# Attention in half graphs, with copies moved from ScalarE to VectorE and a new order of calls

### What is the reference?

```python
# layer 0, x: (64, 128, 256)
q, k, v = heads(x @ Wq.T + bq), heads(x @ Wk.T + bk), heads(x @ Wv.T + bv)        # 8 heads of 32
attn = softmax(q @ k.T / sqrt(32) + log(clip(adj, 1e-8, None)))
x = layer_norm(x + merge(attn @ v) @ Wo.T + bo, gamma, beta)
# layer 1
p = x @ fc_w.T + fc_b
l = (p @ q_w.T + q_b) + (p @ k_w.T + k_b).T + (1 - adj) * -1e9
x = softmax(where(l >= 0, l, 0.01 * l)) @ p + x
# layer 2
Q, K, V = heads(x @ W_q + b_q), heads(x @ W_k + b_k), heads(x @ W_v + b_v)
s = Q @ K.T / sqrt(32) + (x @ w_g[:D])[:, None] + (x @ w_g[D:])[None, :] + b_g + log(adj + 1e-9)
x = merge(softmax(s) @ V) + x
# layer 3: as layer 1, with W_fc, w_q, w_k
```

### Which lines change?

- The transposed attention is handled by half graph: 4 transposes, a copy of one bank (32 copies of 128x512 in place of 16 of 128x1024), 4 attend products, with all counts by half. A half now holds heads 0 to 3 or 4 to 7 (`slot_of` is gone).
- Scaling x1 by gamma and beta (`scale_x1`) and the third layer's values with their gate columns (`dve_values`, items 4 to 7) are copied by VectorE in place of ScalarE.
- At the start, the adjacency is loaded in two parts (graphs 0 and 1 first), the small constants are loaded by the SyncE queue ahead of the third weight, VectorE clips the adjacency (GpSimd before) and makes the low part of the first x (GpSimd before), the logarithm is taken in two parts, and 15 warming products are issued in place of 6.
- The order of the calls on TensorE, ScalarE, VectorE and GpSimd is new throughout. Unused lists of calls are deleted.

The diff, cut to its core (the remaining order of calls continues in the same manner):

```diff
 
-        def pe_transpose_att(pe, n, j):
+        def pe_transpose_att(pe, n, j, hf):
             g = 2 * n + j
-            pe.wait_ge(scale_half, 2 * g + 2)
-            if g == 2 * ITEMS - 1:
+            pe.wait_ge(scale_half, 2 * g + hf + 1)
+            if g == 2 * ITEMS - 1 and hf == 1:
                 pe.wait_ge(last_scale, 1)
             if j:
-                pe.wait_ge(at_done, g)
-                wait(pe, x1t_done, min(n, PAIRS))
+                pe.wait_ge(at_done, 2 * g - 1 + hf)
+                if hf == 0:
+                    wait(pe, x1t_done, min(n, PAIRS))
             elif n == 0:
                 pe.wait_ge(v_done, 1)
             else:
+                pe.wait_ge(at_done, 2 * g - 1 + hf)
                 wait(pe, vx_done, 2 * (n - MASKED_AFTER + 1))
-            for s in range(H):
-                mm = nc.tensor.transpose(at_banks[:, s // HALF, s % HALF * N:(s % HALF + 1) * N], att[:, j, s, :], ident)
+            for s in range(HALF):
+                mm = nc.tensor.transpose(bank[:, AT0 + hf, s * N:(s + 1) * N], att[:, j, hf * HALF + s, :], ident)
             mm.then_inc(at_ready, 1)
 
-        def pe_attend(pe, n, j):
+        def pe_attend(pe, n, j, hf):
 
             g = 2 * n + j
             pe.wait_ge(v_done, n + 1)
-            pe.wait_ge(at_done, g + 1)
+            pe.wait_ge(at_done, 2 * g + hf + 1)
             if j == 0:
                 wait(pe, res_done, min(n, PAIRS))
                 if n > PAIRS:
...
-                mm = nc.tensor.matmul(attend_bank(n, j)[r * DK:(r + 1) * DK, m * PN + j * N:m * PN + (j + 1) * N],
-                                      V[:, n % 2, j, h * DK:(h + 1) * DK], attT[:, j, slot_of(h), :],
-                                      start=True, stop=True)
+            for r in range(HPT):
+                h = hf * HPT + r
+                mm = nc.tensor.matmul(attend_bank(n, j)[r * DK:(r + 1) * DK, hf * PN + j * N:hf * PN + (j + 1) * N],
+                                      V[:, n % 2, j, h * DK:(h + 1) * DK], attT[:, j, h, :], start=True, stop=True)
             mm.then_inc(pv_ready, 1)
 
         def pe_project_out(pe, n):
...
-            pe_warm(pe, 6)
+            pe_warm(pe, 15)
             pe_keys(pe, 0)
             pe_queries(pe, 0)
             pe_values(pe, 0)
             pe_scores(pe, 0)
             pe_gates(pe, 0)
             pe_row0(pe)
+            pe_transpose_att(pe, 0, 0, 0)
             pe_queries(pe, 1)
+            pe_transpose_att(pe, 0, 0, 1)
             pe_keys(pe, 1)
-            pe_transpose_att(pe, 0, 0)
             pe_values(pe, 1)
-            pe_attend(pe, 0, 0)
-            pe_transpose_att(pe, 0, 1)
+            pe_attend(pe, 0, 0, 0)
+            pe_transpose_att(pe, 0, 1, 0)
+            pe_attend(pe, 0, 0, 1)
             pe_scores(pe, 1)
-            pe_attend(pe, 0, 1)
+            pe_transpose_att(pe, 0, 1, 1)
+            pe_attend(pe, 0, 1, 0)
+            pe_attend(pe, 0, 1, 1)
             pe_gates(pe, 1)
             pe_project_out(pe, 0)
             pe_queries(pe, 2)
+            pe_transpose_att(pe, 1, 0, 0)
+            pe_values(pe, 2)
             pe_keys(pe, 2)
-            pe_transpose_att(pe, 1, 0)
-            pe_values(pe, 2)
             pe_transpose_x1(pe, 0)
-            pe_attend(pe, 1, 0)
-            pe_transpose_att(pe, 1, 1)
+            pe_transpose_att(pe, 1, 0, 1)
+            pe_attend(pe, 1, 0, 0)
+            pe_transpose_att(pe, 1, 1, 0)
+            pe_attend(pe, 1, 0, 1)
+            pe_transpose_att(pe, 1, 1, 1)
             pe_scores(pe, 2)
-            pe_attend(pe, 1, 1)
+            pe_attend(pe, 1, 1, 1)
+            pe_attend(pe, 1, 1, 0)
             pe_masked_values(pe, 0, BOTH)
             pe_project_out(pe, 1)
...
         def act_values(act, n):
             act.wait_ge(v_ready, n + 1)
-            wait(act, pv_ready, 2 * (n - 1))
-            if layer_of(n) == 1:
-                wait(act, edge_done, 2 * pair_of(n))
-                nc.scalar.copy(node_b[:, :, :], bank[:, VB:VB + 2, D:DX])
+            wait(act, pv_ready, 4 * (n - 1))
             nc.scalar.copy(V[:, n % 2, :, :], bank[:, v_bank(n):v_bank(n) + 2, 0:D]).then_inc(v_done, 1)
...
             ins.then_inc(exp_half, 1)
 
-        def act_att(act, n, j):
+        def act_att(act, n, j, hf):
             g = 2 * n + j
-            act.wait_ge(at_ready, g + 1)
-            wait(act, pv_ready, g - 1)
-            nc.scalar.copy(attT[:, j, :, :].rearrange("p (b s) n -> p b (s n)", b=2), at_banks).then_inc(at_done, 1)
+            act.wait_ge(at_ready, 2 * g + hf + 1)
+            wait(act, pv_ready, 2 * (g - 2) + hf + 1)
+            nc.scalar.copy(attT[:, j, hf * HALF:(hf + 1) * HALF, :].rearrange("p s n -> p (s n)"), bank[:, AT0 + hf, :])\
+                .then_inc(at_done, 1)
 
         def act_out(act, n, j):
             g = 2 * n + j
-            act.wait_ge(pv_ready, g + 1)
+            act.wait_ge(pv_ready, 2 * g + 2)
             wait(act, out_ready, 2 * n)
             part = slice(j * N, (j + 1) * N)
             src = bank_e.rearrange("p (m c) -> p m c", m=KT)[:, :, part]
             nc.scalar.copy(oT_hi[:, :, part], src).then_inc(ot_hi, 1)
-
-        def act_scale_x1(act, m):
-
-            act.wait_ge(x1t_ready, m + 1)
-            for k in range(KT):
-                ins = nc.scalar.activation(x1T[:, m, k, :], bank[:, AT0, k * PN:(k + 1) * PN], ACT.Identity,
-                                           bias=bcol[:, B_BETA, k:k + 1], scale=bcol[:, B_GAMMA, k:k + 1])
-            ins.then_inc(x1t_done, 1)
...
-        def act_logs(act, f):
-
-            if f == 0:
+        def act_logs(act, part):
+
+            act.wait_ge(clipped, part + 1)
+            if part == 0:
                 act.wait_ge(const_set, 4)
-                act.wait_ge(clipped, 1)
-                nc.scalar.activation(log_adj[:, 0], adj_clip[:, :, :], ACT.Ln, bias=zero_col[:, :]).then_inc(log_done, 1)
-            else:
-                act.wait_ge(load_adj, 16)
-                nc.scalar.activation(log_adj[:, 1], ADJ[:, :, :], ACT.Ln, bias=eps_col[:, :]).then_inc(log_done, 1)
+            graphs = [slice(0, 2), slice(2, G)][part]
+            nc.scalar.activation(log_adj[:, 0, graphs], adj_clip[:, graphs, :], ACT.Ln, bias=zero_col[:, :])\
+                .then_inc(log_done, 1)
+
+        def act_logs_2(act):
+
+            act.wait_ge(load_adj0, 16)
+            act.wait_ge(load_adj, 16)
+            nc.scalar.activation(log_adj[:, 1], ADJ[:, :, :], ACT.Ln, bias=eps_col[:, :]).then_inc(log2_done, 1)
 
         @block.scalar
         def _(act):
-            act.dma_start(small[:, :], smalls).then_inc(load_small, 16)
             nc.scalar.preload_act_table_set('natural_log_exp_and_others')
             act_high_x(act, 0)
+            act_split_w(act, 1)
             act_split_w(act, 2)
-            act_split_w(act, 1)
             act.wait_ge(load_small, 16)
             nc.scalar.mul(bq[:, :, :], bcol[:, B_Q0:B_Q2 + 1:B_Q2 - B_Q0, :], float(DK) ** (-0.5)).then_inc(bq_done, 1)
             act_queries(act, 0)
             act_logs(act, 0)
+            act_logs_2(act)
+            act_split_w(act, 3)
             act_values(act, 0)
             act_high_x(act, 1)
-            act_split_w(act, 3)
             act_exps(act, 0, 0, 0)
             act_exps(act, 0, 0, 1)
             act_exps(act, 0, 1, 0)
             act_exps(act, 0, 1, 1)
+            act_att(act, 0, 0, 0)
+            act_high_late_w(act, 0)
+            act_queries(act, 1)
+            act_att(act, 0, 0, 1)
+            act_values(act, 1)
             act_logs(act, 1)
-            act_queries(act, 1)
-            act_att(act, 0, 0)
...
+        def dve_clip(dve, part):
+
+            dve.wait_ge([load_adj0, load_adj][part], 16)
+            graphs = [slice(0, 2), slice(2, G)][part]
+            nc.vector.tensor_scalar(adj_clip[:, graphs, :], ADJ[:, graphs, :], ADJ_MIN, None, ALU.max).then_inc(clipped, 1)
+
+        def dve_low_x(dve, n):
+
+            dve.wait_ge(xt_hi, n + 1)
+            nc.vector.tensor_tensor(xT_lo[:, :, :], x0T[:, n, :, :], xT_hi[:, :, :].bitcast(FP32), ALU.subtract)\
+                .then_inc(xt_lo, 1)
 
...
+        def dve_values(dve, n):
+            dve.wait_ge(v_ready, n + 1)
+            wait(dve, pv_ready, 4 * (n - 1))
+            wait(dve, edge_done, 2 * pair_of(n))
+            nc.vector.tensor_copy(node_b[:, :, :], bank[:, VB:VB + 2, D:DX])
+            nc.vector.tensor_copy(V[:, n % 2, :, :], bank[:, VB:VB + 2, 0:D]).then_inc(v_done, 1)
+
...
-            wait(dve, at_ready, g - 1)
+            wait(dve, at_ready, 2 * (g - 2) + hf + 1)
             wait(dve, exp_half, 2 * (g - 2) + hf + 1)
             if layer_of(n) == 0:
-                dve.wait_ge(log_done, 1)
+                dve.wait_ge(log_done, 2 if n else 1)
                 edges = log_adj[:, 0, 2 * n + j, :]
             else:
                 dve.wait_ge(edge_done, 2 * pair_of(n) + j + 1)
                 edges = edge_b[:, j, :]
```

(109 more changed lines are left out.)

386 lines of the change are left out of this document (122 added, 264 removed).

### Where does the old version spend its time?

How to read it: one execution, slowest core, us unless ns; L and a number is a source line. 1 busy time by engine, 2 the same in 40 slices (tenths; PEclk the granted TensorE clock), 3 DMA queues, 4 the chain that set the end, 5 groups by cost and what they waited for, 6 DMA issues and landing times. The chain is left out here.

```text
span 139.3 us, 3783 instructions; the slowest of 8 cores (136.7 to 139.3 us)
## 1 busy us (share of the span) xinstructions
PE 119.4 (86%) x1226; PEld 103.9 (75%) x1226; DVE 95.5 (69%) x462; ACT 112.2 (81%) x401; POOL 71.8 (52%) x74
## 2 busy tenths in 40 slices
PE   6139977999898999999999997989998989599771
PEld 2039967979796898889887887887987977577550
DVE  0058095419867978788779695986498468975973
ACT  3040789899979999999989988899879979986450
POOL 1039236569869467499556960367416830860000
PEclk9999996899999999999999999999999999969998
DMA  3999991000000000000000000000000000100204
GB/s 70 221 327 270 370 349 42 2 0 0 5 0 0 5 0 2 0 7 0 0 5 5 0 5 0 2 5 0 0 2 5 0 0 7 75 0 2 80 0 151
DMA packets 2724, 7.02 MB, mean 50 GB/s; under 512 B 272, under 2 KB 1040, under 8 KB 2448
## 3 DMA queue, kind: packets, MB, share of 16 engines
q1 hardware_dynamic: 2560, 6.69, 15.0%
q10 hardware_dynamic: 144, 0.08, 0.4%
HBM read 5.72 MB, written 1.05 MB: 49 GB/s over the span
## 5 line engine op out<-in xcount | busy, mean ns | idle before, releaser
L739 ACT ACTIVATE att<-att,negmax 128x128 f32<-128x128 f32 x128 | 49.6, 394 | 2.5 <-DVE negmax L1101 2.5
L1439 POOL TENSOR_TENSOR att<-att,rsum 128x512 f32<-128x512 f32 (+1 forms) x32 | 33.5, 1062 | 15.7 <-DVE rsum L1110 15.6
L739 ACT ACTIVATION_READ_ACCUMULATOR att<-att,negmax 128x1 f32 x128 | 24.7, 193 | 0.0
L370 PE MATMUL bank<-small,att 128*128 128x128 f32 x128 | 17.9, 285 | 1.6 <-ACT x1T L761 0.6
L747 ACT COPY attT<-bank 128x1024 f32<-128x1024 f32 x16 | 16.2, 1011 | 3.6 <-PE bank L370 3.6
L285 PE MATMUL bank<-xT_hi,w_hi 128*128 128x256 f32 x64 | 12.5, 323 | 7.2 <-DVE w_hi L1030 5.4
L1101 DVE CUSTOM_DVE_ANT_0 att<-bank,log_adj 128x128 f32<-128x128 f32 x64 | 14.2, 285 | 5.6 <-PE bank L353 5.6
L370 PEld LDWEIGHTS bank<-small,att 128*128 128x128 f32 x128 | 14.8, 146 | 3.3 <-POOL att L1439 2.3
L285 PEld LDWEIGHTS bank<-xT_hi,w_hi 128*128 128x128 f32 x64 | 9.9, 215 | 9.0 <-DVE w_hi L1030 6.3
L1101 DVE CUSTOM_DVE_ANT_0 att<-bank,edge_b 128x128 f32<-128x128 f32 x64 | 14.2, 284 | 1.4 <-PE bank L353 1.3
L285 PE MATMUL bank<-xT_hi,w_lo 128*128 128x256 f32 x64 | 11.8, 313 | 0.0
(11 more groups left out here) (100 smaller groups left out, 310.1 us busy)
## 6 DMA issues: line engine op xcount, KB each, us to landing
w_raw<-in_weights SPq DMA_DIRECT2D x1, 1280.0 KB, 13.2
w_raw<-in_weights SPq DMA_DIRECT2D x4, 256.0 KB, 7.1
X<-in_x SPq DMA_DIRECT2D x1, 1024.0 KB, 15.3
x0T<-in_x_t SPq DMA_DIRECT2D x1, 768.0 KB, 9.7
out<-x4T SPq DMA_DIRECT2D x3, 256.0 KB, 2.0
ADJ<-in_adj SPq DMA_DIRECT2D x1, 512.0 KB, 8.0
fc_raw<-in_fc_rev SPq DMA_DIRECT2D x1, 512.0 KB, 11.2
x0T<-in_x_t SPq DMA_DIRECT2D x1, 256.0 KB, 6.2
```

Of the source, the lines that this page charges most:

```text
L370: mm = nc.tensor.transpose(at_banks[:, s // HALF, s % HALF * N:(s % HALF + 1) * N], att[:, j, s, :], ident)
L739: ins = nc.scalar.activation(att[:, j, s, :], att[:, j, s, :], ACT.Exp, bias=negmax[:, j, s:s + 1], scale=-1.0, accum_out=asum[:, j, s:s + 1])
L1439: nc.gpsimd.tensor_tensor(att[:, j, part, :], att[:, j, part, :], rsum[:, j, part].unsqueeze(2).broadcast_to([P, part.stop - part.start, N ...
```

### How long did it take before?

| | us |
|---|---|
| median of 3 runs | 141.29 (141.06 to 141.41) |
| the profiled execution's own time | 141.1 |
| its span on the slowest core | 139.3 (cores 136.7 to 139.3) |
| PE / PE weight load busy | 119.4 / 103.9 |
| ACT busy | 112.2 |
| DVE busy | 95.5 |
| POOL busy | 71.8 |
| mean granted TensorE clock, cores | 0.960 to 0.988 |

### What did the forecast say?

From 30 to 110 us TensorE and ScalarE were taken to share the limit (75.35 and 75.30 of 80 us busy). Gains of 1.2, 1, 0.5 and 0 us gave 141.3 - 2.7 = 138.6 us, range 135.6 to 141.6.

### What happened to the run time?

Change in run time: -0.7%.

The changed kernel took 140.05 us (median of 7 runs, 139.64 to 140.61) against 141.32 for the kernel before beside it: a ratio of 0.993 (0.9908 to 0.9952), or 1.27 us faster. The forecast had been 138.6 us, 2.7 faster: the way was right, and the gain was less than half of it.

A forecast was written before the change was run, and what follows sets the result against it.

The forecast's parts named there:

- a faster clock: At the start: fifteen warming products end near 8 us, so part of TensorE's slow stretch should go; counted 1 us.
- earlier logarithms and exponentials: At the start: the earlier logarithm and exponentials were counted as a gain of 0.5 us.
- VectorE's slack: From 30 to 110 us: VectorE's 17 us of slack can hold x1 (about 3.8 us) and values (some 3).
- The rival that the prediction named: VectorE's extra 7 us delay score additions and keys, extra copies and hops eat the relief: 142.3 us; slower 0.15.
- ScalarE's relief: ScalarE loses 4.4 us net: x1, value and gate copies removed, 2.6 added for split copies; 1.2 counted as gain.
- its term: From 30 to 110 us: 1.2 us of ScalarE's 4.4 counted as gain, since TensorE is as full as ScalarE.
- The tail: At the kernel's end: the tail keeps its chain, so 0 gain.

### Why was the prediction right in its direction and wrong in its size?

The change made the kernel 1.27 us faster where 2.7 had been forecast. (An item is the passage of one pair of graphs through two layers; the start of its score products marks a stage. Stage times are medians of the 8 cores in the profiled execution.) The main cause of the small outcome is that the win at the start did not last: the first scores came 3.1 us sooner, but the next products on TensorE wait for a load that lands at about 17 us in either kernel, and they started only 0.3 us sooner (16.60 against 16.90). At the scores of item 3 the changed kernel was 1.8 us behind (56.80 against 55.01), where the forecast had it 1.5 ahead. From there to the end it won 3.0 us, where 1.2 was forecast.

**The step that failed: the start was taken as time won.** The forecast counted 1 us for a faster clock and 0.5 for earlier logarithms and exponentials as lasting, and checked nothing behind the first scores (the faster clock was to come from 15 warming products, idle work for TensorE ahead of the first loads, in place of 6). These came 3.1 us earlier (15.43 to 12.29), more than forecast; some 1.3 of it was no part of the forecast, as it was there with 6 warming products too. The next call, the gate products of the second layer, needs the load of the second layer's weight. TensorE waited 3.5 us for it on the slowest core, and VectorE, which stands behind the gate products, 4.4 us. With 6 warming products in place of 15 the first scores came 1.8 us later and the kernel took 139.67 us, no more than with 15. The microsecond ascribed to the warming products was worth nothing.

**The clock was looked at only at the start.** TensorE's idle time behind the first scores was followed by about 7 us at 1.2 GHz on five cores and 10 on two, where seven cores of the kernel before had about 3.5 there; three cores had another 3.4 us at 32 to 38 us. Moving VectorE's score additions ahead of the gate work closed ScalarE's 1.8 us gap and brought the second scores only 0.45 us forward (139.82 us). Filling TensorE's idle time with 14 useless products besides kept the clock at 2.4 GHz there and brought them 1.6 us further forward (138.84 us). So the fall of the clock, and not the exponentials, held up the second scores. Of the 1.0 us between these two times up to 0.8 is an accident of another kind, told in the last section, so what the clock cost at the end lies between 0.2 and 1 us by this pair. The forecast had no term for it.

**VectorE's slack was read from an average, a second step that failed.** Of VectorE's time 17 idle microseconds in 80 were to hold x1 and the values "if the calls sit well". The cost per instruction was nearly right (x1 0.530 us each for 0.477, values 0.676). But x1 of item 0 stood behind two small gate operations on VectorE while TensorE waited 1.3 to 1.9 us for it. Those took 0.97 and 1.05 us, where one of them took 0.15 at another time: both started just behind a scaling of GpSimd and ended with it. ScalarE in turn, from which the move had taken 4.1 us of work, idled 3.3 us in all for x1 on core 0 (ACT is ScalarE, DVE VectorE):

```profile
ACT mxT_hi L705 <- DVE x1T L1036: 3.3, 3, 1.6
```

With x1 scaled by ScalarE again the kernel took 139.04 us, 1.0 us less; the stages behind that edit show 0.1 to 0.6 us of it, and the rest is open. The rival that the prediction named, keys and score additions delayed by VectorE's extra work, names the right engine; the instruction that was late was x1 itself.

**Of ScalarE's relief only a part was worth anything.** Its busy time fell by 3.7 us over the span for 4.4 forecast. The copies of values by VectorE gain about 0.7 us in the second half (80.8 us from the scores of item 3 to the end with ScalarE copying them, 80.1 with VectorE, on the same core); the scaling of x1 by VectorE gained nothing.

**The second half won more than its term, and how is only in part shown.** The prediction mentioned that TensorE can start after 4 heads, and gave 1.2 us to this and the relief together; the second half won 3.0. With whole copies in items 2 to 7, everything else as it was, the kernel took 150.19 us. ScalarE had 1.8 us less to copy and idled 9.8 us before its copies. That shows that this order of calls lives on the halves, not what they win over the order of before. A third candidate was not forecast: on core 0 the leaky maximum of the masked layers, a VectorE instruction that GpSimd's scalings held up in the kernel before, took 1.8 us less in all behind the scores of item 3. How the 2.3 us beyond the value copies are split between halves, order and this stays open.

**The tail** was put at 0. From the scores of item 7 to the end the median core took 25.4 us for 26.0. In each kernel one core had a fall of the clock there: the slowest core of before at 120 to 126 us, and core 6 of the changed kernel, its fastest, at 118 to 124. On which core it falls bears on the time of the slowest core; whether that is the change's doing was not tested.

### What carries over to other kernels?

Microseconds won ahead of a fixed arrival, such as a load behind which the in-order lists of two engines stand, last only as far as that arrival, and TensorE's clock may charge for the wait as well: so follow a gain at the start to the next wait on a load before counting it. Slack on an average is no place for an instruction; what matters is what stands ahead of it in its engine's list at the moment when the reader wants it, and whether that can be held up by another engine: here two operations of about 0.15 us took a microsecond each. A table of the same milestone on every core, item by item, splits a small net difference into its large parts, which totals of busy time don't show.

### What did the runs show of the hardware?

**The order of two starts decides most of a microsecond between VectorE and GpSimd.** The leaky maximum of the masked layer (128x256 in SBUF, two SBUF inputs) takes 0.43 us. On core 0 of the changed kernel it started just ahead of GpSimd's scaling:

```profile
52.29 0.43 DVE L1069 SCALAR_TENSOR_TENSOR leaky<-logit 128x256 f32<-128x256 f32 x1
```

```profile
52.30 2.37 POOL L1258 TENSOR_TENSOR att<-att,rsum 128x512 f32<-128x512 f32 x2
```

In the kernel with the values back on ScalarE, at the same place and ahead of anything edited, GpSimd was first by 0.01 us, and the VectorE instruction was held until GpSimd's was over:

```profile
52.12 1.04 POOL L1261 TENSOR_TENSOR att<-att,rsum 128x512 f32<-128x512 f32 x1
52.13 1.31 DVE L1076 SCALAR_TENSOR_TENSOR leaky<-logit 128x256 f32<-128x256 f32 x1
```

The same happened in the kernel with the score additions moved (1.29 us, started 0.03 us behind), and in both the stage from the scores of item 2 to those of item 3 took 12.69 us on core 0 instead of 11.93: about 0.76 us from a race of hundredths. In the kernel before, such losses gave this instruction a mean of 0.70 us over its 7 uses, against 0.43 after the change; the longest, on core 0:

```profile
78.28 1.04 POOL L1439 TENSOR_TENSOR att<-att,rsum 128x512 f32<-128x512 f32 x1
78.35 1.25 DVE L1178 SCALAR_TENSOR_TENSOR leaky<-logit 128x256 f32<-128x256 f32 x1
```

The Trainium skill, SBUF — State Buffer, section "Who interferes with whom", says that a VectorE instruction with two SBUF inputs contends with a GpSimd instruction that reads SBUF, that the lock is exclusive for the whole instruction, and that "Issue order, not op shape, decides who blocks." The trace agrees: 0.43 us when first, 1.29 to 1.31 when second by 0.01 to 0.03 us. The gate operations that held up x1 are the same case: 0.97 and 1.05 us when second. In this kernel an experiment that moves anything ahead of such a pair can gain or lose 0.8 us by that alone, so a stage table has to be read beside its time.

**Useless products can keep the clock up.** Fourteen 128x512 bf16 products in a stretch where TensorE waited took 3.19 us of its idle time, and the granted clock was 1.00 where it had been 0.50 to 0.70; the next scores came 1.6 us sooner. A lower clock behind such idle time could be seen in the trace of the kernel before, at 22 to 26 us. What it is worth at the end of the kernel is less sure: 1.2 us together with the moved additions, against the changed kernel.
